# Two gate reloads, the gate bias, the scan step and the Fourier-weight combination moved in the order of a two-pass kernel

## The edit

Five groups of moves; the operations and their sizes stay as they are.

- Transfers: the first octet's x of half 1 is loaded ahead of the bias row. The reload of gate half 0 for octet 1 moves from before the last gate store to behind it. The wait for the second half of the scan (`s_split[1]`) and the first four copies of its states move from behind `second_pass(5, 1)` to between `second_pass(5, 0)` and `second_pass(5, 1)`; the other four follow behind `second_pass(5, 1)`.
- The start, TensorE: the gate bias is added behind tile 0's products, one projection bias behind tile 1's, and the second spread of the token scale is done behind tile 1 and not tile 2.
- The start, VectorE: the gate logits of tiles 1 to 6 are taken behind the statistics in their slot.
- The scan step of VectorE in the first pass stands behind the sum `sum_zrow`.
- The pairs of M's products: the copy of the even part stands at the end of its ScalarE slot, the combination one slot later on VectorE, and the split into halves one slot later on ScalarE and GpSimd.

```diff
@@ -426,9 +426,6 @@
                 if dynamic or v + 2 < OCTETS:
                     sp.wait_ge(s_bn, v * 8 + 4 * q + 12)
                     load_x(v + 2, q, s_xl)
-                if not dynamic and v == OCTETS - 1 and q == 1:
-                    sp.wait_ge(s_gst[0], 16 * OCTETS)
-                    load_gate(1, 0)
                 sp.wait_ge(s_gsig, v * 8 + 4 * q + 4)
                 sp.dma_start(gate_v[v, q], gate_sb[:, q]).then_inc(s_gst[q], 16)
 
@@ -440,8 +437,8 @@
             sp.dma_start(x_sb[:, 0, 2:4], x_v[0, 0][:, 2:4]).then_inc(s_xl[0], 16)
             sp.dma_start(turned_sb[0][:, 0:2], xt_v[0, 0][:, 0:2]).then_inc(s_xtfirst, 16)
             sp.dma_start(turned_sb[0][:, 2:4], xt_v[0, 0][:, 2:4]).then_inc(s_xtl[0], 16)
+            load_x(0, 1, s_xl)
             sp.dma_start(bias_rep[:], bias_rows[:, 0]).then_inc(s_brow[0], 16)
-            load_x(0, 1, s_xl)
             load_turned(0, 1)
             for q in range(2):
                 sp.wait_ge(s_bn, 4 * q + 4)
@@ -492,12 +489,11 @@
                 sp.dma_start(out_v[v, q], out_sb[:, q]).then_inc(s_bst[q], 16)
 
             def second_pass(v, q):
-                if before(v, 1):
+                if isinstance(v, int) and v == 0:
+                    sp.wait_ge(s_gst[q], 16 * OCTETS)
+                else:
                     sp.wait_ge(s_v, v * 8 + 4 * q + 4)
-                    load_gate(v + 1, q)
-                elif q == 1:
-                    sp.wait_ge(s_gst[1], 16 * OCTETS)
-                    load_gate(1, 1)
+                load_gate(v + 1, q)
                 if before(v, 1):
                     store_result(v - 1, q)
                 sp.wait_ge(s_bnorm, v * 8 + 4 * q + 4)
@@ -505,13 +501,12 @@
 
             for v in range(6):
                 second_pass(v, 0)
+                if v == 5:
+                    sp.wait_ge(s_split[1], 1)
+                    replicate_states(1, 0)
                 second_pass(v, 1)
-            sp.wait_ge(s_split[1], 1)
-            replicate_states(1, 0)
-            second_pass(6, 0)
             replicate_states(1, 1)
-            second_pass(6, 1)
-            with sp.Fori(7, OCTETS - 1) as v:
+            with sp.Fori(6, OCTETS - 1) as v:
                 second_pass(v, 0)
                 second_pass(v, 1)
             for v in (OCTETS - 2, OCTETS - 1):
@@ -676,8 +671,6 @@
                     gate_weight_high(0)
                     gate_weight_high(1)
                 scan_slot(0, n)
-                if isinstance(n, int) and pair_at(n - 1) is not None:
-                    copy_even(pair_at(n - 1))
                 if exists(n + 2):
                     hi(n + 2, k + 2)
                 if isinstance(n, int) and n == -2:
@@ -697,8 +690,10 @@
                 if isinstance(n, int) and n in WEIGHTS_HIGH:
                     frequency_weights_high(WEIGHTS_HIGH.index(n))
                 split_slot(0, n)
-                if isinstance(n, int) and pair_at(n - 2) is not None:
-                    combined_high(pair_at(n - 2))
+                if isinstance(n, int) and pair_at(n - 1) is not None:
+                    copy_even(pair_at(n - 1))
+                if isinstance(n, int) and pair_at(n - 3) is not None:
+                    combined_high(pair_at(n - 3))
 
 
             def b_hi(n, k):
@@ -859,8 +854,8 @@
                     fold_rows(ROW_FOLDS.index(n))
                 if isinstance(n, int) and n in COLUMN_FOLDS:
                     fold_columns(COLUMN_FOLDS.index(n))
-                if isinstance(n, int) and pair_at(n - 2) is not None:
-                    combined_low(pair_at(n - 2))
+                if isinstance(n, int) and pair_at(n - 3) is not None:
+                    combined_low(pair_at(n - 3))
 
 
             def residual(n, k, v):
@@ -1308,8 +1303,7 @@
                     prepare_gate_weights()
                 if isinstance(n, int) and n == 1:
                     dve.wait_ge(s_gbias, 1)
-                if isinstance(n, int) and 1 <= n < 8:
-                    gate_logits(n - 1, n - 1, 0)
+                    gate_logits(0, 0, 0)
                 if isinstance(n, int) and n == 3:
                     projection_bias()
                 if isinstance(n, int) and n == SCAN_BRANCH[0]:
@@ -1320,6 +1314,8 @@
                     token_scale(v * 2 + (k + 3) // 4, (k + 3) // 4 % 2)
                 if exists(n + 2) and not (isinstance(n, int) and n == -1):
                     scaled(n + 2, (k + 2) % 8, v if k < 6 else v + 1)
+                if isinstance(n, int) and pair_at(n - 2) is not None:
+                    combine(pair_at(n - 2))
                 if k % 4 == 1 and exists(n + 3):
                     token_inverse((k + 3) // 4 % 2)
                 if isinstance(n, int) and n == -3:
@@ -1340,15 +1336,13 @@
                 elif exists(n + 8):
                     a_statistics(n + 8, k, v + 1)
                     dve.wait_ge(s_bn, n + 9)
-                if exists(n - 1) and not (isinstance(n, int) and n < 8):
+                if exists(n - 1) and not (isinstance(n, int) and n == 1):
                     gate_logits(n - 1, (k - 1) % 8, v if k >= 1 else v - 1)
                 if exists(n + 8) and not (isinstance(n, int) and n < 4):
                     aggregate(n + 8, k, 8, s_aggr)
-                scan_slot(0, n)
-                if isinstance(n, int) and pair_at(n - 1) is not None:
-                    combine(pair_at(n - 1))
                 if k % 4 == 1 and exists(n - 4):
                     sum_zrow(v if k == 5 else v - 1, 0 if k == 5 else 1)
+                scan_slot(0, n)
                 split_slot(0, n)
                 if isinstance(n, int) and n in PREPARATION:
                     PREPARATION[n]()
@@ -1622,10 +1616,8 @@
                 if isinstance(n, int) and n == -3:
                     sum_gate_weights()
                     gate_bias_products(0)
-                    projection_bias_products(1)
                     spread_token_scale(0, 0)
                     gate_bias_products(1)
-                    add_gate_bias()
                 if k == 2 and exists(n - 8):
                     z_transpose(v - 1)
                 if isinstance(n, int) and n == 54:
@@ -1634,9 +1626,11 @@
                     sum_w()
                 if exists(n):
                     products(n, k, v)
-                if isinstance(n, int) and n == 2:
-                    spread_token_scale(1, 1)
-                if k % 4 == 1 and before(n, 2) and exists(n + 3):
+                if isinstance(n, int) and n == 0:
+                    add_gate_bias()
+                if isinstance(n, int) and n == 1:
+                    projection_bias_products(1)
+                if k % 4 == 1 and before(n, 0) and exists(n + 3):
                     spread_token_scale(v * 2 + (k + 3) // 4, (k + 3) // 4 % 2)
                 check_slot(0, n)
                 if pair_at(n) is not None:
```

## The program it belongs to

```python
# x: (8, 2048, 512)
def attn(x):
    xn = (x - mean(x)) / sqrt(var(x) + 1e-5) * ln_gamma + ln_beta
    delta = sigmoid(xn @ w_delta + b_delta)        # 16 states
    B_t = xn @ w_in + b_in
    gate = sigmoid(xn @ w_gate + b_gate)           # 512 x 512
    h[t] = tanh((h[t-1] * delta[t]) @ A + B_t[t])  # scan over 2048 steps
    return (h @ C) * gate + x
def ffn(x):
    w = complex(w_freq_real, w_freq_imag)          # 512 x 512
    return real(ifft(fft(x) @ w)) + bias
x = layernorm(x + attn(x))
x = layernorm(x + ffn(x))
```

## Where the time went without the edit

| | before |
|---|---|
| time, median of three runs | 890.39 us |
| profiled execution: its own time, its span | 890.39 us, 888.6 us |
| busy: TensorE (PE) | 850.6 us, 96% |
| busy: VectorE (DVE) | 752.7 us, 85% |
| busy: ScalarE (ACT) | 559.7 us, 63% |
| busy: GpSimd (POOL) | 576.1 us, 65% |
| HBM read, written | 139.53 MB, 67.11 MB |

### Its profile

How to read it: one execution, slowest core, us unless ns; L and a number is a source line. 1 busy time by engine, 2 the same in 40 slices (tenths; PEclk the granted TensorE clock), 3 DMA queues, 4 the chain that set the end, 5 groups by cost and what they waited for, 6 DMA issues and landing times.

```text
span 888.6 us, 16580 instructions
## 1 busy us (share of the span) xinstructions
PE 850.6 (96%) x5074; PEld 455.2 (51%) x5106; DVE 752.7 (85%) x1513; ACT 559.7 (63%) x1066; POOL 576.1 (65%) x906
## 2 busy tenths in 40 slices
PE   8799999999889999999999999999999999999996
PEld 5345455454445555554555555554455555555553
DVE  7878888889999888888789999989878888888883
ACT  5244444543454445444368888888878887888887
POOL 4555556678664555656656666676767776777782
PEclk9999999999999999999999999999999999999998
DMA  8478888777656666777546565657868667767743
GB/s 307 161 267 301 312 309 316 252 268 255 233 195 225 203 204 246 261 254 248 204 150 234 194 235 190 236 195 228 252 226 282 220 237 251 243 231 235 264 163 142
DMA packets 94190, 209.53 MB, mean 236 GB/s; under 512 B 3760, under 2 KB 5040, under 8 KB 90160
## 3 DMA queue, kind: packets, MB, share of 16 engines
q1 hardware_dynamic: 93840, 208.49, 68.7%
q10 hardware_dynamic: 288, 0.27, 0.1%
HBM read 139.53 MB, written 67.11 MB: 233 GB/s over the span
## 4 chain that ended last, share of the span: by engine, by line
PE 62%; DVE 14%; issue 11%; POOL 9%; ACT 3%; DMA 1%; another core or an unknown queue 0%; POOLq 0%; DVEq 0%; ACTq 0%
PE bank L1501 16%; PE bank L1502 16%; PE bank L1504 16%; PE bank L1472 6%; POOL lo_sb L791 5%; PE bank L1657 3%; PE bank L1584 2%; DVE bn L1217 2%; DVE xs_sb L1249 2%; DVE gsum_sb L1264 2%; PE bank L1564 1%; ACT hi_sb L550 1%; DVE zh_sb L1133 1%; DMA x_sb<-x 1%; POOL a_rstd L777 1%
## 5 line engine op out<-in xcount | busy, mean ns | idle before, releaser
L791 POOL TENSOR_TENSOR lo_sb<-xs_sb,hi_sb 128x512 f16<-128x512 f32 x128 | 150.5, 1176 | 148.2 <-ACT hi_sb L550 148.2
L1501 PE MATMUL bank<-wg_hi,hi_sb 128*128 128x512 f16 x508 | 193.1, 380 | 8.4 <-DVE gsum_sb L1264 5.2
L870 POOL TENSOR_TENSOR x_sb<-x_sb,gate_sb 128x512 f32<-128x512 f32 x120 | 153.1, 1276 | 71.9 <-DMA x_sb<-x 57.6
L1501 PE MATMUL bank<-w_re_sb,hi_sb 128*128 128x512 f16 x512 | 194.0, 379 | 2.0 <-DVE w_ring L1375 1.4
L1502 PE MATMUL bank<-w_re_sb,hi_sb 128*128 128x512 f16 x512 | 194.0, 379 | 0.0
L1502 PE MATMUL bank<-wg_lo,hi_sb 128*128 128x512 f16 x508 | 192.8, 379 | 0.0
L550 ACT ACTIVATE hi_sb<-xs_sb 128x512 f16<-128x512 f32 x128 | 80.5, 629 | 168.3 <-DVE xs_sb L1249 165.3
L1504 PE MATMUL bank<-w_re_sb,lo_sb 128*128 128x512 f16 x512 | 131.4, 379 | 0.0
L1504 PE MATMUL bank<-wg_hi,lo_sb 128*128 128x512 f16 x508 | 131.2, 381 | 0.0
L1254 DVE SCALAR_TENSOR_TENSOR lo_sb<-bank,hi_sb 128x512 f16<-128x512 f32 x128 | 88.5, 692 | 49.5 <-ACT hi_sb L710 46.5
L718 ACT ACTIVATE norm_sb<-x_sb,lift_bias,rstd 128x512 f32<-128x512 f32 x128 | 103.1, 806 | 24.3 <-POOL lift_bias L883 23.7
(11 more groups left out here) (198 smaller groups left out, 1341.9 us busy)
## 6 DMA issues: line engine op xcount, KB each, us to landing
x_sb<-x SPq DMA_DIRECT2D x63, 1024.0 KB, 6.4
gate_dram<-gate_sb SPq DMA_DIRECT2D x32, 1024.0 KB, 5.2
out<-out_sb SPq DMA_DIRECT2D x31, 1024.0 KB, 5.3
gate_sb<-gate_dram SPq DMA_DIRECT2D x30, 1024.0 KB, 7.1
out_sb<-x_turned SPq DMA_DIRECT2D x16, 1024.0 KB, 7.3
norm_sb<-x_turned SPq DMA_DIRECT2D x15, 1024.0 KB, 7.3
w_ring<-gate_dram SPq DMA_DIRECT2D x2, 1024.0 KB, 9.6
x_sb<-x SPq DMA_DIRECT2D x2, 512.0 KB, 5.4
```

Of the source, the lines that this page charges most:

```text
L791: pool.tensor_tensor(lo_sb[:, k % 4], xs_sb[:, k % 2], hi_sb[:, k % 4], ALU.subtract).then_inc(s_lo, 1)
L870: pool.tensor_tensor(x_sb[:, k // 4, k % 4], x_sb[:, k // 4, k % 4], gate_tile(n, k), ALU.add).then_inc(s_v, 1)
L1501: nc.tensor.matmul(dst, hi_sb[:, slot_of, t], w_hi[:, t], start=(t == 0), stop=False)
```

## A guess before measuring

The prediction took the second pass to be bound by TensorE, busy 196.6 of the 200 us from 500 to 700 us. It summed 890.4 + 5 + 1 - 1 - 1 = 894.4 us and predicted 894.3 us, range 890.6 to 897.6.

## Timing with the edit

Run time went up by 1.0%.

The changed kernel takes 898.19 us (median of 6 runs, 895.88 to 901.18), the kernel before 888.84 us (6 runs, 887.99 to 890.50): a ratio of 1.0103 with a 95% interval of 1.0082 to 1.0124, or 9.4 us slower. The median of all 23 executions of the changed kernel is 897.55 us.

The account below looks back on a forecast made before the run.

Parts of the forecast that it names:

- the gate reload of octet 1 near 452 us: Half 0's reload, behind the gate store, lands at 456.6 us, 1.5 us late; TensorE loses about 1 us.
- the gate reload of octet 6 near 618 us: Half 1's reload lands near 622.7 us for use at 616.47; VectorE stands still 6.2 us, 5 us lost.
- 2 us of gains: 1 us from the start, and 1 us from the pairs and the scan step's place together.
- 0.7 was forecast: At octet 6's late gate reload in the second pass, TensorE has about 0.7 us to spare.
- The forecast's other price there: At octet 1's late reload, used at 455.07 us: 1.5 us late, of which TensorE loses only about 1 us.
- five or six slow matmuls near 43 us: At the start, TensorE waits 2.45 us before tile 6, then runs five or six matmuls at lower clock.
- 1 us for the start: At the start, the earlier spread frees VectorE sooner but makes TensorE wait for GpSimd behind tile 1: 1 us gained.
- 1 us for the pairs and the scan step's place: From 200 to 400 us: ScalarE's high half freed from the even copy, scan step later in its slot; together 1 us gained.
- The strongest way to a faster kernel: Late load lands within 4 us, costing TensorE 2 us; start gives 2.5, pair stage 3 us: about 887 us; faster 0.10.

## Afterwards

### Why the prediction was wrong in size and right in direction

The forecast was slower, 894.3 us, with 80% for slower; the kernel is slower, but by 9.4 us and not 4, and 898.19 us lies outside the range that ended at 897.6. (The forecast was added up from 890.4 us, 1.5 us above the median of six runs, so the miss in the change is larger than the one in the time; the median of all 23 executions, 897.55 us, lies at the end of the range.) The sum had three terms. 1 us was forecast for the gate reload of octet 1 near 452 us, and it measured 3.5 to 4.9. 5 us were forecast for the gate reload of octet 6 near 618 us, and that place measured 6.0 to 7.7. 2 us of gains were forecast, and 1.1 measured, within noise. So the step that failed most is the first: its landing time was too short and the lower clock behind it was not counted. In the second the load of x and, again, the clock were left out.

**Main cause.** SyncE issues all large transfers from one list in program order. The change put a wait for the end of the scan (its states are copied then) ahead of a gate reload, a store and a load of x that did not depend on it, and the list stood still from 597.4 to 611.99 us. This is the second place, near 618 us, where the engines then wait. With this wait and the copies moved alone, the kernel before went from 888.36 to 896.02 us; with them put back, the changed kernel went from 898.19 to 892.16 us. The second cause, at the first place near 452 us, is the gate reload that was moved behind the last gate store: with that alone put back the changed kernel took 894.69 us, and with both put back 887.31 us, which is the time before within its interval (ratio 0.9970 to 1.0006). In medians that is 6.0 us for the wait and the copies, 4.9 for the reload and -1.1 for all the rest of the change, together the 9.8 us between 888.36 and 898.19 (the kernel before was at 888.84 beside the changed kernel and at 888.36 beside these runs, so 0.5 us of it is no part of the change). The shares depend on the order: put back first, the reload is worth 3.5 us and the wait and the copies then 7.4.

**The gate in the second place was nearly right.** The forecast had the gate half land near 622.7 us, VectorE stand still for 6.2 us and TensorE lose 5. It was issued at 614.58, landed in 6.7 us at 621.3, and VectorE waited 5.16 us, of which TensorE lost 4.05 (it had 1.1 us to spare, and 0.7 was forecast without a row that shows it). By the Trainium skill, page "DMA: Bandwidth & Descriptors", section "Anatomy of one DMA — SWDGE (gpsimd) path", a transfer's semaphore wait happens on the sequencer that issues it, before dispatch, and the DMA engines themselves do not wait. The trace, whose loads are issued by SyncE, agrees: from 597.4 to 611.99 us SyncE issued nothing, and the loads behind started only then.

**What failed there: the load of x behind the same wait was left out.** The forecast looked at the gate alone. In the kernel before x was issued at 612.48 us, took 8.1 us and so landed at 620.6, and GpSimd used it at 620.72: it had 0.1 us to spare, less than the gate, which had been requested 16 us ahead of its use. After the change it was issued 3.3 us later and took 11.9 us, as it was the last of a bunch. This made a second wait of 3.62 us on VectorE, of which TensorE lost 1.10. With the gate request put ahead of the wait and the store and x left behind it, the kernel still took 896.19 us and the place cost 5.19 us in its trace instead of 6.40, so the late load of x would by itself hold it up nearly as long. In the changed kernel's trace TensorE's 4.05 and 1.10 us and the 1.4 us of lower clock (below) make about the 6.40.

**The first place was mis-sized: 1 us forecast, 3.5 to 4.9 measured.** That the reload would be late was right: the forecast had it land in 7.1 us, the median of all these loads, 1.5 us too late, and TensorE lose 1 us. It was issued 0.4 us behind a 1 MB store and took 8.5 us (8.5 to 9.2 in the four traces that have it there, 5.2 to 5.7 in the four in which it goes ahead of the store, before included), so VectorE waited 2.93 us (up to 3.62 in the others) and TensorE 1.95. And then comes the clock, with 1.7 us more. The traces give 3.70 to 6.01 us for the whole place, so some of it is in smaller waits. The forecast's other price there, that TensorE has about 0.5 us to spare, was 1.0 in the trace.

**The clock was counted as a gain at the start and never as a cost.** Behind each of the two new waits TensorE ran the next tile at the lower level in the changed kernel's trace. The tile that started at 455.21 us took 4.91 us and the one at 622.93 us 4.68 us, where 3.24 is usual: 1.7 and 1.4 us lost. In the trace with the wait and the copies put back, where only the first place is left, the tile behind it took 5.97 us, or 2.7 us lost. With the gate of the second place requested ahead of the wait, the clock did not fall behind the first place: TensorE waited 2.64 us there, against 2.58 in the trace just named, and the place cost 3.70 us and not 6.01. So the lower clock comes in some executions and not in others, and the two traces put its price at 2.3 to 2.7 us there. (The forecast did read such a stretch in the trace of before, as five or six slow matmuls near 43 us; they are eight.) The Trainium skill, page "TensorE: Matmul & The Clock Gate", section "Part 1: The HAM clock gate", says that the clock is set by how busy the engine has been recently. The trace agrees in kind: the granted clock went from 1.00 to 0.50 behind the wait at 452 us, and from 1.00 to 0.53 behind the one at 618 us.

**The gains: right for the pairs, open for the start.** The forecast was 1 us for the start and 1 us for the pairs and the scan step's place. The latter gave 1.3 us together (1.28 to 1.36 between tiles 12 and 124 of the first pass in all six traces that have them; 0.09 the other way between two traces that do not). Which of them gave it was not tried. The start gave 3.15 us in the changed kernel's trace, 1.39 in another and 0.01 to 0.32 in the other four, with the same code; a second trace of the start before the change is 0.59 ahead of the first. What the start is worth by itself is not shown. A kernel with all these gains and neither late transfer measured 1.1 us less than before, within noise.

**The strongest way to a faster kernel** was a load that lands in 4 us together with 5.5 us of gains. It landed in 6.7 us.

### What to carry to other kernels

When a wait moves up in a list that issues transfers in order, price every transfer behind it and not only the first: for each, take its issue time, its landing time and its first use from the trace, and look for the one with the least to spare. A transfer that leaves later may also leave in company, and then its usual landing time is too short: 11.9 us instead of 8.1 for x, 8.5 instead of 5.2 to 5.7 for the gate reload right behind a store. Add what TensorE runs at the lower clock behind each new wait (1.4 to 2.7 us here). Putting one of two late transfers right may win little, since the other then sets the end.

### What the runs showed of the hardware that was not expected

- Behind waits of TensorE of 1.95 to 4.82 us near 452 and 618 us the granted clock was down for 3 to 6 us in most traces: behind the one of 1.95 us at 452 us the matmuls took 0.63 us instead of 0.38 until 458.8 us. After a wait of 2.28 us that ended at 29.80 us in the same trace it did not fall at all, nor behind the 2.64 us near 456 us of one trace and the 2.85 us near 631 us of another. At the start it differed between traces of the same code: from 30 to 35 us it was 1.00 in one and 0.50 to 0.72 in the five others. Those with 1.00 and with 0.66 stood 3 us apart by tile 12; that the clock is all of the 3 us is not shown.
- The changed kernel spreads more than the one before: 895.60 to 901.95 us over 23 executions. Those above 899 us had a mean granted clock of 0.987 to 0.991 and those below 0.990 to 0.995. That fits a clock that falls for a longer or shorter time behind the new waits, but no trace of a 900 us execution shows it.
